# The causal mask of the paired score maxima: by matmul, or inside VectorE's fused add and minimum

## The diff under test

From the third group on, the masking matmuls of the first pass are left out in the causal groups. VectorE holds a row of 384 zeros followed by the triangle in SBUF (`MASK_ROW`), and for each head of a diagonal block one `tensor_tensor_reduce` adds its last `keys` columns to the scores, multiplies by -1, and takes the minimum along the row into `NM`; the elementwise result goes to `UNUSED`. So a diagonal block has two VectorE instructions, each over `keys` scores, in place of one reduction over both heads. The other blocks, the first two groups, and the second layer stay as they were.

```diff
+        MASK_ROW = sb("MASK_ROW", [P, HALF], F32, att)
+        UNUSED = sb("UNUSED", [P, 2, 2, HALF], BF16, att)
...
+        def masked(u, qt, c):
+            return causal_of(u) and c == qt // 4
+
+        def mask_on_vector(u):
+            return u >= 2
...
-                    if causal_of(u) and c == qt // 4:
+                    if masked(u, qt, c) and not mask_on_vector(u):
                         for e in range(2):
                             at = e * HALF + keys - P
                             last = nc.tensor.matmul(slot(it)[:, at:at + P], idb[:], mask_q, start=False, stop=True,
...
+                        if it == ("max", 2, 0):
+                            nc.vector.memset(MASK_ROW[:, 0:HALF - P], 0.0).then_inc(s_mask_row, 1)
+                            nc.vector.tensor_copy(MASK_ROW[:, HALF - P:HALF], mask_q).then_inc(s_mask_row, 1)
+                            dve.wait_ge(s_mask_row, 2)
+                        if masked(u, qt, c) and mask_on_vector(u):
+                            at = i * 4 + qt % 4
+                            sums = slot_use[it] % 2
+                            wait_slot_free(dve, it)
+                            for e in range(2):
+                                last = nc.vector.tensor_tensor_reduce(
+                                    UNUSED[:, sums, e, 0:keys], slot(it)[:, e * HALF:e * HALF + keys],
+                                    MASK_ROW[:, HALF - keys:HALF], -1.0, -NEG, ALU.add, ALU.min,
+                                    NM[:, half, c, 8 * e + at:8 * e + at + 1])
+                            emptied(last, it)
+                            continue
```

More of the change, by code:

```diff
@@ L270, in build_kernel @@
         s_masks = sem("s_masks")
+        s_mask_row = sem("s_mask_row")
         s_init = sem("s_init")
```

## What the kernel has to compute

```python
def _L0_attn_ref(x, W_qkv, b_qkv, W_proj, b_proj):      # H = 16 heads, dk = 8, T = 1024
    qkv = x @ W_qkv + b_qkv
    q, k, v = jnp.split(qkv, 3, axis=-1)
    ...
    attn = jnp.einsum('bhqd,bhkd->bhqk', q, k) / math.sqrt(dk)
    causal = jnp.triu(jnp.full((T, T), -jnp.inf, dtype=attn.dtype), k=1)
    attn = jax.nn.softmax(attn + causal, axis=-1)
    scores = jnp.einsum('bhqk,bhkd->bhqd', attn, v)
    ...
x = L0_attn_x
x = x + _layernorm(_L0_attn_ref(_layernorm(x, axis=-1), ...), axis=-1)
x = x + _layernorm(_L0_ffn_ref(_layernorm(x, axis=-1), ...), axis=-1)
```

## The kernel as it stood

| | before |
|---|---|
| median of 3 runs | 1685.8 us |
| profiled execution: its own time | 1686.67 us |
| its span | 1684.5 us |
| TensorE matmuls (PE) busy | 1448.1 us (86%) |
| VectorE (DVE) busy | 1166.7 us (69%) |
| ScalarE (ACT) busy | 989.0 us (59%) |
| GpSimd (POOL) busy | 478.2 us (28%) |
| granted TensorE clock, mean | 0.938 of full speed |

### Its profile

How to read it: one execution, slowest core, us unless ns; L and a number is a source line. 1 busy time by engine, 2 the same in 40 slices (tenths; PEclk the granted TensorE clock), 3 DMA queues, 4 the chain that set the end, 5 groups by cost and what they waited for, 6 DMA issues and landing times. The chain is left out here.

```text
span 1684.5 us, 26068 instructions
## 1 busy us (share of the span) xinstructions
PE 1448.1 (86%) x9456; PEld 541.8 (32%) x9456; DVE 1166.7 (69%) x1764; ACT 989.0 (59%) x2151; POOL 478.2 (28%) x677
## 2 busy tenths in 40 slices
PE   3069999999999898999899999999999999520997
PEld 1013333333433332222222222222222222120997
DVE  4166776677677678978788788888888885030665
ACT  0015665666566565677677777767777777400443
POOL 2205102522340522241204313013210003035566
PEclk9559999999999999999999999999999999855999
DMA  2610712623352272216112432126322201249331
GB/s 69 164 40 15 188 45 66 172 74 97 94 132 68 68 195 82 72 32 159 54 54 69 124 98 67 43 85 198 124 85 79 68 14 39 54 138 304 103 89 47
DMA packets 83672, 158.65 MB, mean 94 GB/s; under 512 B 13079, under 2 KB 42010, under 8 KB 83260
## 3 DMA queue, kind: packets, MB, share of 16 engines
q1 hardware_dynamic: 80220, 148.61, 31.3%
q0 software_dynamic: 3328, 8.41, 1.4%
HBM read 84.36 MB, written 80.25 MB: 98 GB/s over the span
## 5 line engine op out<-in xcount | busy, mean ns | idle before, releaser
L786 DVE TENSOR_REDUCE NM<-slot 128x2 f32<-128x1024 f32 (+3 forms) x896 | 956.8, 1107 | 275.4 <-PE slot L555 138.9
L747 ACT ACTIVATE PT<-stb 128x512 f32<-128x512 f32 (+3 forms) x1792 | 879.0, 554 | 386.4 <-PE stb L656 238.9
L656 PE MATMUL stb<-Q,K 75*128 75x512 bf16 (+6 forms) x1792 | 530.5, 364 | 11.7 <-ACT PT L747 6.4
L627 PE MATMUL OB<-PT,VG 128*32 128x512 f32 (+3 forms) x3584 | 441.1, 564 | 1.0 <-ACT PT L747 0.7
L555 PE MATMUL slot<-K,Q 64*128 64x512 bf16 (+3 forms) x1792 | 334.9, 371 | 78.0 <-DMA Q<-q_scratch 39.6
L656 PEld LDWEIGHTS stb<-Q,K 75*128 75x128 bf16 (+1 forms) x1792 | 146.0, 97 | 401.3 <-ACT PT L747 273.7
L555 PEld LDWEIGHTS slot<-K,Q 64*128 64x128 bf16 x1792 | 86.2, 93 | 411.4 <-issue 190.4
L892 POOL TENSOR_SCALAR NMP<-NM 128x16 bf16<-128x16 f32 x64 | 13.0, 204 | 717.5 <-DVE NM L793 467.3
L662 PE MATMUL stb<-MASKS,idb 128*128 128x128 bf16 x512 | 103.4, 221 | 0.0
L627 PEld LDWEIGHTS OB<-PT,VG 128*32 128x32 f32 x3584 | 70.9, 108 | 85.8 <-ACT PT L747 48.5
L1234 ACT ACTIVATE MID<-pH,WS 128x128 f32<-128x128 f32 x160 | 45.8, 368 | 62.0 <-PE pH L1259 62.0
(11 more groups left out here) (120 smaller groups left out, 962.8 us busy)
## 6 DMA issues: line engine op xcount, KB each, us to landing
q_scratch<-partsq SPq DMA_DIRECT2D x48, 384.0 KB, 7.1
k_scratch<-partsk SPq DMA_DIRECT2D x48, 384.0 KB, 6.5
K<-k_scratch SPq DMA_DIRECT2D x64, 288.0 KB
Q<-q_scratch SPq DMA_DIRECT2D x64, 288.0 KB
heads_scratch<-OT SPq DMA_DIRECT2D x64, 256.0 KB, 6.7
sorted_scratch<-in_no_token SPq DMA_DIRECT2D x8, 962.5 KB
XS<-sorted_scratch SPq DMA_DIRECT2D x40, 192.5 KB, 2.4
Q<-NMT SPq DMA_DIRECT2D x256, 3.0 KB
```

Source lines behind the costliest of these rows:

```text
L627: last = nc.tensor.matmul(OB[32 * j:32 * j + 32, off:HALF], VG[:, n % 2, kt, h, :], PT[:, m % 2, j, off:HALF], start=first, stop=last_of, ...
L656: last = nc.tensor.matmul(o[:, off:HALF], K3[SCORE_ROWS[e], u % BUFS, e, i * T + kt * P:i * T + (kt + 1) * P], Q3[SCORE_ROWS[e], u % BUFS, ...
L747: nc.scalar.activation(PT[:, m % 2, j, off:HALF], stb[:, k % 3, off:HALF], ACT.Exp, scale=SCALE).then_inc(exp_done, 1)
L786: emptied(nc.vector.tensor_reduce(top_of[:, i::2, qt % 4], slot(it)[:].rearrange("p (e k) -> p e k", e=2)[:, :, 0:keys], AX.X, ALU.max, ne ...
```

## Forecast, written ahead of the run

TensorE was taken to set the pace in the causal layer. Freeing 57 us there, less 22 us of new waits, left a net gain of 35 us: 1651 us predicted, between 1634 and 1672.

## Measured

The edit saved 0.78% of the run time.

The changed kernel took 1673.95 us (median of 4 runs, 1672.39 to 1674.11), against 1686.32 us for the kernel before beside it (median of 4, 1684.86 to 1689.8). The ratio is 0.9922, with a 95% interval of 0.9904 to 0.9939: about 13 us faster by the ratio, 12.4 by the medians, where 35 were forecast, and 2 us outside the range.

A forecast was written before the change was run, and what follows sets the result against it.

The forecast's parts named there:

- the 57 on which the prediction built: TensorE, causal layer: us freed by leaving out 448 masking matmuls, the middle of 49 and 66.
- Direction: Whole kernel: faster by over 0.2% at chance 0.87, within 0.2% at 0.04, slower by over 0.2% at 0.09.
- The price of the matmuls: TensorE, causal groups: 448 matmuls at 0.147 us each free about 66 us, or 224 pairs at 0.22 us, 49 us.
- VectorE's extra work: VectorE, 224 masked blocks: the fused pair costs 270 ns more than the reduction, 60 us; load about 430 of 480 us.
- VectorE's slack behind the mask: VectorE, maxima over 2 x 128 scores: 26.8 us of work, 37.8 us idle behind line 562, slack the mask creates.
- The waits: TensorE, wide masked blocks with two score buffers: new waits for VectorE, charged 20 to 25 us.
- The strongest way to the slower side: VectorE, fused operation at half the reduction's rate: 150 us more besides the 60, 1725 us; slower had chance 0.09.

## Afterwards

### Why the prediction was wrong

**The main cause: the masking matmuls were worth 35 us and not their busy time, and about half of that was given back, most of it as waits.** With the 448 matmuls left out and nothing in their place, so that VectorE had no extra work at all, the kernel gained 17.3 us (1669.9 against 1687.2), not the 57 on which the prediction built. The prediction's sum was 57 us freed on TensorE, less 22 us of new waits, for a gain of 35 us; the kernel with the whole change gained about 13 (1673.95 us against 1686.32).

**Direction: right.** TensorE did set most of the pace in the causal part (the 526 us of the kernel before in which the change acts), and taking matmuls off it made the kernel faster, by 13 us.

**The price of the matmuls: too high.** The prediction divided the group's busy time of 75.3 us by 512 for 66 us, then moved half way to a single place in the timeline that showed 0.22 us a pair. The recorded 0.29 us of a pair overlaps with the next matmuls. From start to start 141 of the 224 pairs cost 0.12 us, and only the 82 ahead of the value weighing, with one other, cost 0.22: 35 us in all, not 57. This is the first and largest mis-sized term of the sum that gave the time. A second pair put in front of each shifted the next start by 0.11 to 0.12 us.

**VectorE's extra work: far too high.** The prediction took 0.27 us a block, 60 us, from the fixed cost of a three-operand instruction, and so a VectorE at 430 of 480 us. Measured, the pair takes 0.08 to 0.09 us more than the reduction, 19 us in all: over 512 keys the second instruction starts 0.61 us after the first, whose record lasts 0.68. VectorE was busy for 389 of 509 us in the causal part. Put in alone, with the matmuls kept, the pairs cost 1.9 us.

**VectorE's slack behind the mask: misread.** The prediction read 37.8 us of idle time ahead of the reductions over 2 x 128 scores as slack that the mask creates. One wait of 32.3 us, ahead of the very first of them at 82 us, makes up most of it; the other 63 had 5.5 us together.

**The waits: the total near the charge by luck, and mostly from other sources.** The prediction charged 22 us for waits of TensorE on the wide masked blocks, caused by VectorE's new work. About 18 us did come back (35 worth, 16.8 gained in the causal part), and some 3 more outside it. But without any new work on VectorE the gain was no more than 17.3 us, so nearly all of it came back all the same. TensorE's waits for VectorE rose in that part only from 16.6 to 19.0 us; 4.4 of the 16.6 stood at three places where in the changed kernel TensorE waits for GpSimd instead, 6.7 us in all. There the split of the maxima stood behind a residual add of 2.35 us, and each wait was followed by a stretch of some microseconds at a granted clock near 0.50, where only one of the three shorter waits before was. By the Trainium skill, "TensorE: Matmul & The Clock Gate", section "What's actually happening", the array's clock is gated down to 1.2 GHz when it has been idle; the 0.50 behind the waits agrees. With the add moved behind the split in both kernels, the mask change is worth 20.2 us (1677.0 to 1656.8) instead of about 13. So the place of one GpSimd instruction accounts for some 7 us of the shortfall.

**What is left of the shortfall.** With GpSimd's add out of the way, 21.1 of the 35 us arrive in the causal part. Of the other 14, about 8 are TensorE's waits for VectorE to empty the two score buffers, which rise from 12.6 to 20.3 us; they are at 17.6 us even with plain reductions and no mask, so 5 of the 8 come with a faster TensorE and 3 with the fused instruction. About 2 are waits for a normalized input from GpSimd. The last 4 or so stay open. They may be short waits for ScalarE's exponentials, which the overlap of matmul records hides: the weight loads' wait for `PT` rose from 78.9 to 87.5 us ahead of the scores and from 6.3 to 12.5 ahead of the weighing (in the kernels with the early add). Or the pairs may be worth less than 35 us: outside its recorded waits TensorE's time fell by 31.5 us (499.7 to 468.2, with the add behind the split and a mean granted clock of 0.993 in both kernels). No run changed ScalarE, so neither is shown.

**The strongest way to the slower side** was that the fused add and minimum goes at half the reduction's rate. It does not: 687 ns for 512 elements and 285 for 128 is 1.05 ns an element, the reduction's own rate. The 1725 us given for that case also do not follow from its terms: a part of 580 us in place of 530 adds 50 us to 1686, which is 1736.

### What to carry to other kernels

Price a small matmul by the time from its start to the next instruction's start, at several places with different followers, and never by busy time over count: here the two differed by a factor of nearly two. An engine at 95% busy is still not the only one that sets the pace: adding 26 us to TensorE cost 14 in the causal part, removing 35 gained 17, so a change of its work counted for about a half. Before a change that lets the busiest engine arrive earlier, look for chains on the quiet engines that stand just ahead of its waits; here moving one GpSimd add by a few steps was worth 17 us in the changed kernel (1673.95 to 1656.78), more than the change itself.

### What the runs showed of the hardware

- Three TensorE waits of 2.0 to 2.3 us were each followed by 2.5 to 5 us at a granted clock near 0.50; without the first of them the clock stayed at 1.00 from 350 to 358 us.
- The fused add and minimum with an accumulator is two records on VectorE, 687 and 83 ns at 512 elements, yet two in a row start 0.61 us apart: the read-out of 83 ns does not add to it.
- A VectorE add over 16 columns with both inputs in SBUF took 2.01 us beside a GpSimd add of 2.34 us, and 0.18 us where it came ahead of that add.
